# Attention denominators in four 32-column strips per block, with work regrouped on VectorE and ScalarE

### What is the reference?

```python
xn = layernorm(x)
# attention, each token sees itself and the 16 before it
q, k, v = xn @ wq.T, xn @ wk.T, xn @ wv.T
q, k = rmsnorm(q, q_norm_w), rmsnorm(k, k_norm_w)
attn = einsum('bqhd,bkhd->bhqk', q, k) * scale + bias      # bias: slopes, -inf outside the window
attn = softmax(attn, axis=-1)
out = einsum('bhqk,bkhd->bqhd', attn, v) @ wo.T
# feed forward
xr = mu_r * xn + (1 - mu_r) * xn_prev
xk = mu_k * xn + (1 - mu_k) * xn_prev
ffn = sigmoid(xr @ W_r) * (square(relu(xk @ W_k)) @ W_v)
y = x + out + ffn
```

### What does the change do?

The sums of the exponentials are no longer formed in each step for eight heads, in two matmuls of 64 output columns, but once per block of two steps, in four matmuls of 32 output columns each; each strip holds the sums for one step's half. One reciprocal per block follows. ScalarE copies the products with V out of PSUM into qbuf; VectorE then multiplies them there, strip by strip. The scaled inputs of W_r (`mix(xry, ...)`), the T sums for them (`t12(tt, XR)` and so on) and the copy of the 16 halo tokens stand earlier in VectorE's order, ahead of attention. The relu of F0 and F1 is applied to half of the results as ScalarE copies them out of PSUM, and the rest of relu and square is done in two groups. At the start, one scaling of the layer norm stands ahead of the second variance, and GpSimd's third weight sum waits for two T sums.

```diff
-    ones64 = sb("ones64", [128, 64])
+    ones32 = sb("ones32", [128, 32])
...
             if tt + st > 0:
-                e.wait_ge(s_att, NSTEP * tt + st)
+                e.wait_ge(s_ncopy, NSTEP * tt + st)
             for par in range(2):
                 p4 = pbuf[0:kw, 1024 * (st % 2) + 448 * par:1024 * (st % 2) + 448 * par + 4 * qlen]
-                e.matmul(psN[64 * par:64 * par + 64, 0:4 * qlen],
-                         vbuf[0:kw, 256 * (st // 2) + 128 * pair + 64 * par:256 * (st // 2) + 128 * pair + 64 * par + 64],
-                         p4, start=True, stop=True)
-            for par in range(2):
-                p4 = pbuf[0:kw, 1024 * (st % 2) + 448 * par:1024 * (st % 2) + 448 * par + 4 * qlen]
-                mm = e.matmul(psO[64 * par:64 * par + 64, 0:4 * qlen], ones64[0:kw, :],
+                mm = e.matmul(psN[64 * par:64 * par + 64, 0:4 * qlen],
+                              vbuf[0:kw, 256 * (st // 2) + 128 * pair + 64 * par:256 * (st // 2) + 128 * pair + 64 * par + 64],
                               p4, start=True, stop=True)
             mm.then_inc(s_pv, 1)
+            if pair == 1:
+
+                if tt + st > 1:
+                    e.wait_ge(s_rec, NB * tt + st // 2)
+                for par in range(2):
+                    for k in range(2):
+                        g = 32 * (2 * par + k)
+                        mm = e.matmul(psO[g:g + 32, 0:4 * qlen], ones32[0:kw, :],
+                                      pbuf[0:kw, 1024 * k + 448 * par:1024 * k + 448 * par + 4 * qlen],
+                                      start=True, stop=True)
+                mm.then_inc(s_den, 1)
...
             e.wait_ge(s_s, NSTEP * tt + st + 1)
-            if NSTEP * tt + st >= 2:
-                e.wait_ge(s_pv, NSTEP * tt + st - 1)
+            if tt + st > 1:
+                e.wait_ge(s_den, NB * tt + st // 2)
...
-        def normalise(tt, st):
-            qoff, qlen = BLOCKS[st // 2]
-            e.wait_ge(s_pv, NSTEP * tt + st + 1)
-            e.reciprocal(rden[:, 0:4 * qlen], psO[:, 0:4 * qlen])
-            e.drain()
-            e.tensor_tensor(qbuf3[:, st % 2:8:2, qoff:qoff + qlen], v3(psN[:, 0:4 * qlen], qlen),
-                            v3(rden[:, 0:4 * qlen], qlen), op=ALU.mult).then_inc(s_att, 1)
+        def denominators(tt, b):
+            qlen = BLOCKS[b][1]
+            e.drain()
+            e.wait_ge(s_den, NB * tt + b + 1)
+            e.reciprocal(rden[:, 0:4 * qlen], psO[:, 0:4 * qlen]).then_inc(s_rec, 1)
+
+        def normalise(tt, b, k):
+            qoff, qlen = BLOCKS[b]
+            e.wait_ge(s_ncopy, NSTEP * tt + 2 * b + k + 1)
+            e.drain()
+            for row in range(0, 128, 32):
+                g = 64 * (row // 64) + 32 * k
+                q = qbuf3[row:row + 32, k:8:2, qoff:qoff + qlen]
+                op = e.tensor_tensor(q, q, v3(rden[g:g + 32, 0:4 * qlen], qlen), op=ALU.mult)
+            if k == 1:
+                op.then_inc(s_att, 1)
...
         ln_reciprocal(1, 0, n0)
-        ln_variance(2, PART_PS[1][1], l1, TT)
         e.drain()
         ln_scale(0, 4, 0, n0).then_inc(s_xn, 1)
+        ln_variance(2, PART_PS[1][1], l1, TT)
         ln_scale(4, 8, 0, n0).then_inc(s_xn, 1)
...
             k_reciprocal(0)
             c12(tt, QM)
+            for ci in range(4):
+                mix(xry, MUR, ci)
             c22(tt, QL)
+            for ci in range(4, 8):
+                op = mix(xry, MUR, ci)
+            op.then_inc(s_xr, 1)
             c12(tt, QL)
...
             e.drain().then_inc(s_v, 1)
+            e.tensor_copy(xn3[:, :, 0:HALO], xn3[:, :, TILE:TT]).then_inc(s_halo, 1)
...
+            t12(tt, XR)
             add_mask(tt, 0)
-            mix(xry, MUR, 0)
-            mix(xry, MUR, 1)
+            t3(tt, XR)
+            t4(tt, XR)
             add_mask(tt, 1)
-            normalise(tt, 0)
             c22(tt, F0)
             add_mask(tt, 2)
-            normalise(tt, 1)
-            mix(xry, MUR, 2)
-            mix(xry, MUR, 3)
+            denominators(tt, 0)
+            normalise(tt, 0, 0)
             c12(tt, F0)
             add_mask(tt, 3)
-            normalise(tt, 2)
-            mix(xry, MUR, 4)
-            mix(xry, MUR, 5)
+            normalise(tt, 0, 1)
...
+        def evacuate(j):
+            return AF.Relu if j in (F0, F1) else AF.Copy
...
-                op = e.copy(dst, v3(psD[b][:, lo:hi], 256))
+                op = e.activation(dst, v3(psD[b][:, lo:hi], 256), evacuate(j))
...
+        def take(tt, st):
+            qoff, qlen = BLOCKS[st // 2]
+            e.wait_ge(s_pv, NSTEP * tt + st + 1)
+            e.copy(qbuf3[:, st % 2:8:2, qoff:qoff + qlen], v3(psN[:, 0:4 * qlen], qlen)).then_inc(s_ncopy, 1)
+
+        def square_relu(tt, j, row):
+            if row == 0:
+                finished(tt, j)
+            k = kact3[:, 4 * row + 2 * (j - F0):4 * row + 2 * (j - F0) + 2, :]
+            e.activation(k[:, :, 256:512], k[:, :, 256:512], AF.Relu)
+            e.drain()
+            e.activation(k, k, AF.Square).then_inc(s_kact, 1)
...
             c11(tt, F0)
+            take(tt, 0)
             exps(tt, 1)
             p1_copy(tt, F1)
+            take(tt, 1)
             exps(tt, 2)
...
+                if n == 2:
+                    e.wait_ge(s_t, 2)
                 e.wait_ge(s_w[n % 4], 16 * (n // 4 + 1))
                 weight_sums(n, True, True)
```

More of the change, by code:

```diff
@@ L20 @@
 BLOCKS = [(0, 112), (112, 112), (224, 112), (336, 112), (448, 64)]
-NSTEP = 2 * len(BLOCKS)
+NB = len(BLOCKS)
+NSTEP = 2 * NB
 NU = 11
@@ L171, in build_program @@
     s_vmm, s_v, s_halo, s_xk, s_xr = sem("vmm"), sem("v"), sem("halo"), sem("xk"), sem("xr")
+    s_ncopy, s_den, s_rec = sem("ncopy"), sem("den"), sem("rec")
     s_s, s_mask, s_exp, s_pv, s_att = sem("s"), sem("mask"), sem("exp"), sem("pv"), sem("att")
@@ L299, in front @@
             elif j == O0:
-                e.wait_ge(s_att, NSTEP * tt + NSTEP)
+                e.wait_ge(s_att, NB * tt + NB)
             elif j == W0:
@@ L661, in vector_program @@
         e.memset(onesd[:, :], 1.0 / float(D))
-        e.memset(ones64[:, :], 1.0).then_inc(s_init, 1)
+        e.memset(ones32[:, :], 1.0).then_inc(s_init, 1)
         e.wait_ge(s_vec, 16)
@@ L742, in vector_program @@
             t4(tt, XK)
+            t12(tt, XR)
             add_mask(tt, 0)
-            mix(xry, MUR, 0)
-            mix(xry, MUR, 1)
+            t3(tt, XR)
+            t4(tt, XR)
             add_mask(tt, 1)
-            normalise(tt, 0)
             c22(tt, F0)
             add_mask(tt, 2)
-            normalise(tt, 1)
-            mix(xry, MUR, 2)
-            mix(xry, MUR, 3)
+            denominators(tt, 0)
+            normalise(tt, 0, 0)
             c12(tt, F0)
             add_mask(tt, 3)
-            normalise(tt, 2)
-            mix(xry, MUR, 4)
-            mix(xry, MUR, 5)
+            normalise(tt, 0, 1)
             add_mask(tt, 4)
-            normalise(tt, 3)
-            mix(xry, MUR, 6)
-            mix(xry, MUR, 7).then_inc(s_xr, 1)
-            e.drain()
-            e.tensor_copy(xn3[:, :, 0:HALO], xn3[:, :, TILE:TT]).then_inc(s_halo, 1)
+            denominators(tt, 1)
+            normalise(tt, 1, 0)
             c22(tt, F1)
             add_mask(tt, 5)
-            normalise(tt, 4)
-            t12(tt, XR)
+            normalise(tt, 1, 1)
             add_mask(tt, 6)
-            normalise(tt, 5)
-            t3(tt, XR)
-            t4(tt, XR)
+            denominators(tt, 2)
+            normalise(tt, 2, 0)
             c12(tt, F1)
             add_mask(tt, 7)
-            normalise(tt, 6)
+            normalise(tt, 2, 1)
             add_mask(tt, 8)
-            normalise(tt, 7)
+            denominators(tt, 3)
             c22(tt, R0)
+            normalise(tt, 3, 0)
             add_mask(tt, 9)
-            normalise(tt, 8)
+            normalise(tt, 3, 1)
             c12(tt, R0)
-            normalise(tt, 9)
+            denominators(tt, 4)
+            normalise(tt, 4, 0)
+            normalise(tt, 4, 1)
             e.drain()
@@ L982, in scalar_program @@
             c11(tt, F0)
+            take(tt, 0)
             exps(tt, 1)
             p1_copy(tt, F1)
+            take(tt, 1)
             exps(tt, 2)
             c21(tt, F0)
+            take(tt, 2)
             exps(tt, 3)
-            square_relu(tt, F0)
+            square_relu(tt, F0, 0)
+            square_relu(tt, F0, 1)
             p5_copy(tt, F1)
             u2(tt, F1)
+            take(tt, 3)
             exps(tt, 4)
             c11(tt, F1)
+            take(tt, 4)
             exps(tt, 5)
@@ L995, in scalar_program @@
             c21(tt, F1)
+            take(tt, 5)
             exps(tt, 6)
-            square_relu(tt, F1)
+            take(tt, 6)
             exps(tt, 7)
+            square_relu(tt, F1, 0)
             p5_copy(tt, R0)
             u2(tt, R0)
+            square_relu(tt, F1, 1)
             c11(tt, R0)
+            take(tt, 7)
             exps(tt, 8)
             p1_copy(tt, R1)
```

(4 more changed lines are left out.)

### Where does the old version spend its time?

One profiled execution on the slowest core, in us unless ns is written; L12 is line 12 of the kernel. 1 busy time (PEld: TensorE's weight loads), 2 busy tenths in 40 slices (PEclk: granted clock), 3 DMA queues, 4 the chain that ended last, 5 costly groups with the idle time before them and its releaser, 6 DMA issues.

```text
span 1262.4 us, 15454 instructions; the slowest of 8 cores (1259.5 to 1262.4 us)
## 1 busy us (share of the span) xinstructions
PE 1243.3 (98%) x5738; PEld 1006.2 (80%) x5738; DVE 651.2 (52%) x617; ACT 274.7 (22%) x396; POOL 477.6 (38%) x354
## 2 busy tenths in 40 slices
PE   6999999999999999999999999999999999999997
PEld 5887777888888777788888867788888876778886
DVE  5528585643542777454525468644534375753213
ACT  2120323411112133221112123323111202322110
POOL 7425033354353422353353523333354151333540
PEclk8999999999999999999999999999999999999999
DMA  7031021341342013141351202214333320112411
GB/s 239 4 130 67 28 106 67 122 145 68 107 160 100 34 67 133 67 134 67 96 171 67 101 34 101 100 68 133 134 100 100 122 79 10 58 68 106 161 67 67
DMA packets 29865, 119.67 MB, mean 95 GB/s; under 512 B 2528, under 2 KB 8928, under 8 KB 18784
## 3 DMA queue, kind: packets, MB, share of 16 engines
q1 hardware_dynamic: 29792, 118.68, 27.2%
HBM read 110.28 MB, written 8.39 MB: 94 GB/s over the span
## 4 chain that ended last, share of the span: by engine, by line
PE 96%; DVE 1%; DVEq 1%; POOL 1%; issue 0%; DMA 0%; ACT 0%; SPq 0%; POOLq 0%; ACTq 0%
PE psD L279 81%; PE psD L348 5%; PE psS L362 3%; PE psN L377 3%; PE psO L382 2%; POOL sumx L1065 1%; PE psS L436 1%; PE psD L467 0%; PE psN L459 0%; DMA xn<-xin 0%; PE psO L472 0%; DVE pbuf L629 0%; PE psO L523 0%; PE psN L522 0%; DVEq L562 0%
## 5 line engine op out<-in xcount | busy, mean ns | idle before, releaser
L279 PE MATMUL psD<-tbuf,wslot 128*128 128x256 f32 x2176 | 491.7, 381 | 2.2 <-DVE pbuf L549 1.1
L279 PEld LDWEIGHTS psD<-tbuf,wslot 128*128 128x128 f32 x2176 | 412.5, 191 | 73.6 <-issue 18.5
L1051 POOL TENSOR_TENSOR wslot<-wslot 128x512 f32<-128x512 f32 x84 | 118.5, 1410 | 717.8 <-DMA wslot<-w_all 717.8
L1057 POOL TENSOR_TENSOR wslot<-wslot 128x512 f32<-128x512 f32 x84 | 120.0, 1428 | 12.2 <-issue 0.4
L1055 POOL TENSOR_TENSOR wslot<-wslot 128x512 f32<-128x512 f32 x84 | 122.6, 1459 | 0.0
L279 PE MATMUL psD<-xn,wslot 128*128 128x256 f32 x480 | 112.1, 385 | 4.3 <-DVE xn L659 3.5
L279 PE MATMUL psD<-xkr,wslot 128*128 128x256 f32 x512 | 116.1, 382 | 0.0
L1053 POOL TENSOR_TENSOR wslot<-wslot 128x512 f32<-128x512 f32 x84 | 111.0, 1321 | 12.3 <-issue 0.5
L610 DVE RECIPROCAL rden<-psO 128x448 f32<-128x448 f32 (+1 forms) x40 | 108.7, 2717 | 12.9 <-PE psO L382 12.7
L279 PE MATMUL psD<-xry,wslot 128*128 128x256 f32 x512 | 115.3, 381 | 0.0
L279 PEld LDWEIGHTS psD<-xkr,wslot 128*128 128x128 f32 x512 | 96.0, 190 | 23.9 <-issue 11.5
(11 more groups left out here) (148 smaller groups left out, 989.7 us busy)
## 6 DMA issues: line engine op xcount, KB each, us to landing
wslot<-w_all SPq DMA_DIRECT2D x86, 1024.0 KB, 7.5
xry<-xin SPq DMA_DIRECT2D x4, 2048.0 KB, 16.1
xn<-xin SPq DMA_DIRECT2D x3, 2048.0 KB, 9.6
yout<-xry SPq DMA_DIRECT2D x8, 512.0 KB, 11.2
yout<-xry SPq DMA_DIRECT2D x16, 256.0 KB, 10.0
wslot<-w_all SPq DMA_DIRECT2D x4, 512.0 KB, 7.7
xn<-xin SPq DMA_DIRECT2D x8, 136.0 KB, 4.3
xn<-xin SPq DMA_DIRECT2D x8, 128.0 KB, 5.3
```

The source lines that it names most:

```text
L279: mm = e.matmul(ps[:, 256 * i:256 * i + 256], slot[:, 512 * quad + 128 * c:512 * quad + 128 * c + 128], rhs[:, c, :], start=(first and i = ...
L1051: e.tensor_tensor(s1, a21, a22, op=ALU.add)
L1057: e.tensor_tensor(s4, a12, s2, op=ALU.subtract).then_inc(s_s34, 1)
```

### How fast was the old version?

| what | value |
|---|---|
| time, median | 1264.09 us |
| time, lowest | 1263.84 us |
| time of the profiled execution | 1263.93 us |
| its span on the slowest core | 1262.4 us |
| spans of the eight cores | 1259.5 to 1262.4 us |
| TensorE, matmuls | 1243.3 us busy, 98% of the span |
| TensorE, weight loads (they overlap matmuls) | 1006.2 us, 80% |
| VectorE | 651.2 us, 52% |
| ScalarE | 274.7 us, 22% |
| GpSimd | 477.6 us, 38% |
| chain that ended last, by engine | PE 96%, DVE 1%, DVEq 1%, POOL 1% |

### Did it help?

Faster: a run takes 1.0% less time than it did.

The changed kernel takes 1251.32 us, the kernel before 1263.96 us beside it: a ratio of 0.9898, 95% interval 0.9884 to 0.9912. That is 12.6 us less, clear of the noise and inside 2%. Some executions show the cores of one die at a lower clock and take longer; they are left out of this ratio and of all that follow.

What follows compares the result with a forecast made beforehand. TensorE, busy 98% of the span, was taken to bound the kernel. Sums saved 15.7 us, less 1.5 us for strip changes and V product; start and mixes might cancel: 1264 - 14 = 1250 us, range 1245 to 1258.

Steps and rivals of the forecast that it cites:

- what bounds the kernel, and what hides: Whole kernel: TensorE, busy 98% of the span, bounds it; only its dropped work and the start's waits count; VectorE's extra stays hidden.
- The price of hiding: VectorE per block: one reciprocal (2.96 us) and two multiplies fewer, eight strip multiplies at 0.62 us more; about 0.8 us more.
- strip changes and the V product that stands alone: TensorE in attention: 1.5 us taken off the saving for strip changes and the tail of the V product.
- 15.7 us for the sums: TensorE's sums in attention: 0.86 us saved in each of 16 full blocks, 0.49 us in each of 4 small ones.
- The strips themselves: A full block's sums on TensorE: four strips run beside each other, about 0.85 us instead of 1.72 us for two steps.
- the earlier scaling: Start of the kernel: scaling the layer norm earlier can cut TensorE's 3.5 us wait by about 1 us.
- the mixes moved into tile 0: Start of the kernel: mixes moved ahead may cost tile 0 as much as the earlier scaling gains, about 1 us.
- The way to a slower kernel: Sums in attention: strips run one after another, 3.1 us per block instead of 1.72, about 1289 us; slower by over 2%: 0.03.

### Why was the prediction right, and where its terms were off?

**The main cause, shown.** The kernel was 12.6 us faster because TensorE, which fills the span and has no gaps in the attention stretches, spends less time on the sums of the exponentials. Four 32-column strips run beside each other: they took 0.89 us, while two strips took 0.88 us. One group per block in place of one per step shortens a tile from 305.63 to 302.88 us, 11.0 us in four tiles. With two strips at every step instead of four at every block, and all else as changed, the kernel took 1267.2 us against 1251.3 us, so without the sharing across the two steps of a block there is no gain at all.

**Right: what bounds the kernel, and what hides.** The prediction said that only TensorE's own work and the waits at the start count. VectorE's busy time rose from 651 to 696 us, and yet TensorE's busy time fell by 9.8 to 12.2 us, according to the core. The price of hiding was set too low: the prediction gave a strip multiply 0.62 us and VectorE some 0.8 us more per block, 16 us in 20 blocks. A strip multiply of a full block took 0.69 us on average, reciprocals and multiplies together rose by 24.5 us, and T sums, some of which now run beside GpSimd's weight sums, by some 15 us. All but the small waits below stayed hidden.

**Mis-sized: strip changes and the V product that stands alone.** The prediction counted 15.7 us for the sums and took off 1.5 us for strip changes and the tail of the V product, 14.2 us in all; 11.0 us came. The strips themselves were sized well (0.85 us forecast, 0.89 us measured). The term that was too small is the 1.5 us. The kernel before ran the V product and the sums both at 64 columns, and the product lasted 0.80 us to the next start; now it lasts 0.90 us before strips and 0.91 us before a full-width product. That is 0.2 us per full block, and with the strips' 0.04 us it leaves 0.62 us of a full block (3.32 to 2.70 us) where 0.86 us had been counted before the deduction; a small block gives 0.29 us where 0.49 us had been counted. The measured deduction is 15.7 - 11.0 = 4.7 us. That the change of width is the reason is argued from which groups grew longer; no run changed the width alone. The row of older 32-column matmuls could not show this cost: their 16 instructions follow one another at one width, so a change of width is in that row once for twice the work.

**Mis-sized the other way: the start.** The prediction gave the earlier scaling 1 us and took the same off for the mixes moved into tile 0. The first product starts at 19.7 us instead of 22.3 us on the slowest cores, and with the old start put back the kernel took 1252.97 us, 1.65 us more (the intervals of the two overlap; the traces put the start at 2.0 to 2.5 us). No such cost of the mixes in tile 0 shows: the last broadcast matmuls ahead of tile 0's attention (line 481) start at 113.4 us on the median core, and at 113.3 us with the mixes put back among the attention steps. Between the slowest cores of the two kernels the 12.6 us are made up of 3.0 us up to those matmuls, 2.8 us in the rest of tile 0 and 6.9 us in the three tiles after it, where three times 2.75 us would be 8.25; the waits told next take most of the difference. That the forecast of 14 us came so close was in part luck: one term was too large and the other too small.

**Not foreseen, small.** The T sums placed ahead of the first mask made TensorE wait on three cores, for 0.7 to 1.1 us in all; with the mask first the exponential that TensorE waits for was done 4.1 us ahead, and the wait was gone on all eight cores. And moving the mixes helped a little: with them back among the attention steps TensorE waited up to 0.7 us per tile for them and the kernel took 1252.75 us. Both are near the limit of what the times resolve; the waits are what the traces show.

**The way to a slower kernel** that the prediction named was strips that run one after another, for 1289 us. Four strips in 0.89 us rule it out.

### What carries over to other kernels?

Where TensorE fills the span, look for matmuls that stream the same number of columns with few output columns, and issue them together: the third and fourth strip were free here. When pricing such a change, count the changes of width too, by comparing start to start across the groups that follow one another, because the cost can appear in the group ahead (the V product, 0.80 to 0.90 us). Work moved earlier on a helper engine can itself delay the first item of the next chain: put the item that the busy engine waits for first, as with the mask here.

### What did the runs show of the hardware?

VectorE and GpSimd hold each other up. In the changed kernel a T sum of 128 x 1024 elements took 2.1 to 2.3 us while GpSimd formed weight sums, which then took 2.0 to 2.2 us; by itself a T sum took 1.2 us (at 433.01 us in the same trace), and the median weight sum of line 1096 took 1.27 us. The Trainium skill, "GPSIMD Engine Reference", Specifications, says that GpSimd shares its SBUF interfaces with VectorE and that VectorE instructions with two SBUF inputs contend; this trace agrees, with a factor of 1.6 to 1.9. The rows look more like taking turns than like a slower pace for both, as far as GpSimd's rough spans tell: with the first mask put ahead of the T sums, a weight sum that began at 427.18 us took its usual 1.27 us, and the T sum that began 0.18 us behind it took 2.16 us and ended 1.07 us after it.

TensorE's granted clock fell at the start of the kernel before. Windows of core 1 (stretch in us, its length, busy us of PE, PEld, DVE, ACT, POOL, the granted clock as a share of 2.4 GHz, DMA share, GB/s):

```profile
18.00:22.30 4.30, 0.67 (x2) 0.28 (x3) 2.96 (x3) 0.80 (x2) 3.62 (x3) 0.64 0.96 325
22.30:28.00 5.70, 5.54 (x16) 4.27 (x16) 5.63 (x4) 0.07 (x1) 5.07 (x4) 0.67 0.96 323
```

TensorE had waited 3.64 us for the scaling; the mean of 0.64 and 0.67 is a stretch partly at 1.2 and partly at 2.4 GHz, and the first 16 instructions took 5.54 us. In the changed kernel the same core waited 1.05 us, the clock was 1.00 in both stretches, and they took 3.69 us. On core 2 of the changed kernel, which waited 0.69 us, the clock still was 0.71 in the first stretch, so the shorter wait does not always prevent it. Nor is it the only fall: in the window from 32 to 36 us, behind 32 matmul instructions of 16 columns, the granted clock was 0.50 to 0.81 on all eight cores of the changed kernel (0.57 on core 1, 0.50 on the slowest), and the next 32 instructions of 256 columns took 8.84 us on core 1 and 10.17 us on the slowest core. They took 7.15 us on core 0 of the kernel before, where the clock there was 1.00.
